# Activation sums of a fast-matmul feed-forward, made on TensorE instead of GpSimd

## What was changed

GpSimd no longer adds the parts. For each 128-row block c, TensorE makes a sum T by multiplying the high and the low parts of the quadrants in it with an identity or a minus identity matrix and accumulating in one PSUM bank (`t_item`); ScalarE and VectorE split the bank into high and low parts. In the first half all four sums are made so, in four banks, one block after another: 88 matmuls. In the second half T1 and T3 are (40 matmuls), and VectorE makes T2 and T4 from them in SBUF. In the second half products j = 0 and 1 are placed ahead of the first half's last down projection, and the making of T1 and T3 between its pieces 7 and 10; quadrants are loaded in another order, and the next weights' load ahead of the store of the output. A down projection may begin when three of the four hidden blocks are split. The first weights' sums of the feed-forward are made by GpSimd during self-attention.

```diff
+    def sums(self, pool, count):
+        kh = DC // 2
+        a11, a21, a22 = self.raw[:, 0, 0:kh, :], self.raw[:, 1, 0:kh, :], self.raw[:, 1, kh:DC, :]
+        self.nc.gpsimd.tensor_tensor(self.s_tmp[:, 0], a21, a22, ALU.add).then_inc(self.s_ready, 1)
+        wait(pool, self.s_ready, count + 1)
+        self.nc.gpsimd.tensor_tensor(self.s_tmp[:, 1], self.s_tmp[:, 0], a11, ALU.subtract).then_inc(self.s_ready, 1)
+        self.nc.gpsimd.tensor_tensor(a21, a11, a21, ALU.subtract).then_inc(self.s_ready, 1)
...
+            pool.wait_ge(weights.scaled, 2 * (HP + 1))
+            pool.wait_ge(weights.lo, 2 * (HP + 1))
+            weights.sums(pool, 0)
+            weights.last_sum(pool, 0)
...
+        minus_ident = sb("minus_ident", [P, P], F32R)
+        signs = (keep["ident_r"], minus_ident)
...
-        TS_OF = (0, 1, 3, 2)
-        t_place = lambda i, u, c: quadrant(1, u, c) if i == 1 else four(tz[:, (0, None, 1, 2)[i], u, c, :])
+        T1, T2, T4, T3 = range(4)
+        TERMS = (((1, 0), (0, 1)), ((3, 0), (1, 1), (0, 0)), ((2, 0), (3, 1), (1, 0), (0, 1)), ((3, 0), (1, 1)))
+        def t_place(i, u, c):
+            return quadrant(1, u, c) if i == T3 else four(tz[:, i, u, c, :])
+        def t_count(half, i, c):
+            if half == 0:
+                return 4 * c + i + 1
+            return 16 + {T1: 0, T3: 4, T2: 8, T4: 12}[i] + c + 1
+        def t_bank(half, i, c):
+            return four(ps[i if half == 0 else (2 + c) % 4][:, 0:BW])
+        T2_SUM = (gate[:, 2], gate[:, 3], tmp[:, 1], tmp[:, 2])
+        T4_SUM = (wd_raw[:, 0:BW], wd_raw[:, BW:2 * BW])
...
-                    for q, j in enumerate((0, 3, 1, 6)):
+                    for q, j in ((0, 0), (2, 1), (1, 3), (3, 6)):
                         sp.wait_ge(made, made_count(n - 1, 1, j))
...
+                    load_w(n, 0, half)
                     sp.wait_ge(added, n * ADDS)
                     sp.dma_start(dram["out"][0:HT, :].rearrange("(j p) d -> p j d", p=P), acc[:]).then_inc(out_done, 16)
-                    load_w(n, 0, half)
                     sp.wait_ge(out_done, 16)
                 else:
                     sp.wait_ge(zeroed, 2)
...
-            def sums(n, half, c):
-
-                out = sums_of(c)
-                if half and c < 2:
-                    for q in range(4):
-                        pool.wait_ge(zq_in[q], 32)
-                    pool.wait_ge(hid_lo, 4 * n)
-                    pool.wait_ge(wd_lo, 2 * n)
-                if not half and c == 1:
-                    pool.wait_ge(u_ready, 2)
-                wait(pool, tz_lo, 16 * half + 4 * (c - 1) if c >= 2 else 0)
-                for q in TS_OF:
-                    nc.gpsimd.tensor_tensor(out[q], quadrant(q, 0, c).bitcast(F32), quadrant(q, 1, c).bitcast(F32), ALU.add).then_inc(r_ready, 1)
+                for i in range(2):
+                    wait_alone(pool, weights.loaded[i], n * 32 + (16 * x + 16 * (HP + 1)), passed["pool"])
+                    nc.gpsimd.tensor_tensor(raw[:, i], raw[:, i], keep["ln2"][:].unsqueeze(2).to_broadcast([P, DC, P]),
+                                            ALU.mult).then_inc(weights.scaled, 1)
+                wait(pool, weights.scaled, n * 4 + (2 * x + 2 * (HP + 1)))
+                weights.sums(pool, n * 8 + 4 * x)
+                wait_alone(pool, w_lo, split_count(n, x, 0), passed["pool"])
+                weights.last_sum(pool, n * 8 + 4 * x)
             def step(n, k, half):
                 combine(n, 1)
...
+            def t_item(half, i, c):
+                if half == 0:
+                    wait(pe, tz_lo, t_count(0, i, c - 1) if c else 0)
+                else:
+                    for q, _ in TERMS[i]:
+                        pe.wait_ge(zq_in[q], 32)
+                    if i == T3:
+                        pe.wait_ge(tz_lo, t_count(1, T1, c))
+                out = t_bank(half, i, c).rearrange("p t n -> p (t n)")
+                for at, (q, minus) in enumerate(TERMS[i]):
+                    for u in range(2):
+                        last = nc.tensor.matmul(out, signs[minus][:], quadrant(q, u, c), start=(at == 0 and u == 0),
+                                                stop=(at == len(TERMS[i]) - 1 and u == 1))
+                last.then_inc(t_made, 1)
...
+                if fresh and not half and j < 4:
+                    pe.wait_ge(tz_lo, t_count(0, j, KH - 1))
                 for c in range(KH):
                     if fresh and j in (2, 3, 4, 5):
-                        pe.wait_ge(tz_lo, 16 * half + 4 * c + {4: 1, 3: 2, 2: 3, 5: 4}[j])
+                        pe.wait_ge(tz_lo, t_count(half, {4: T1, 3: T3, 2: T2, 5: T4}[j], c))
                     for i, (u, v) in enumerate(PASSES):
                         last = nc.tensor.matmul(out, slot(j, u)[:, c, :], moving(j, v, c), start=(c == 0 and i == 0),
                                                 stop=(extra is None and c == KH - 1 and i == 2))
...
-            def down(n, k):
-                wait(pe, wd_lo, n * 2 + 2)
-                wait(pe, hid_lo, n * 4 + 4)
-                for at in range(ADDS):
+            def down(n, k, steps=range(ADDS)):
+                for at in steps:
                     j, h = at // 2, at % 2
+                    if at == 0:
+                        wait(pe, wd_lo, n * 2 + 2)
+                        wait(pe, hid_lo, n * 4 + 3)
+                    if at == 6:
+                        wait(pe, hid_lo, n * 4 + 4)
                     wait(pe, added, n * ADDS + (at - 3))
                     for g in range(2):
                         for i, (u, v) in enumerate(PASSES):
...
             def first(n, half):
                 if half:
-                    down(n - 1, 1)
+                    product(n, 0, 0, 0, half, True)
+                    product(n, 0, 0, 1, half, True)
+                    down(n - 1, 1, range(0, 7))
+                    pe.wait_ge(p1_ready, n * 2 + 1)
+                    pe.wait_ge(ev, ev_count(n, 0, 1))
+                    for c in range(KH):
+                        t_item(half, T1, c)
+                    down(n - 1, 1, range(7, 10))
+                    for c in range(KH):
+                        t_item(half, T3, c)
+                    down(n - 1, 1, range(10, ADDS))
                 else:
-                    pe.wait_ge(u_ready, 7)
-                    transpose_u(1)
-                for j in range(7):
-                    if not half and j == 1:
-                        pe.wait_ge(uT_ready, 3)
-                        transpose_u(0)
+                    pe.wait_ge(minus_ready, 1)
+                    for c in range(KH):
+                        for i in range(4):
+                            t_item(half, i, c)
+                        if c == 1:
+                            pe.wait_ge(u_ready, 7)
+                            transpose_u(1)
+                    pe.wait_ge(uT_ready, 3)
+                    transpose_u(0)
+                    product(n, 0, 0, 0, half, True)
+                    product(n, 0, 0, 1, half, True)
+                for j in range(2, 7):
                     product(n, 0, 0, j, half, True)
                 for j in range(7):
                     product(n, 1, 0, j, half, False)
...
-            def t_high(n, half, c):
-                at = sums_of(c)
-                for i, q in enumerate((0, 1, 3, 2)):
-                    act.wait_ge(t_sub, 16 * half + 4 * c + i + 1)
-                    if half and c == 0 and i == 0:
-                        act.wait_ge(made, made_count(n - 1, 1, 6))
-                    nc.scalar.activation(t_place(i, 0, c), at[q], ACT.Copy).then_inc(tz_hi, 1)
+            def t_high(half, i, c):
+                if half and i in (T2, T4):
+                    act.wait_ge(t_sum, 2 * KH * (i == T4) + 2 * c + 2)
+                    source = four(T2_SUM[c] if i == T2 else T4_SUM[c % 2])
+                else:
+                    act.wait_ge(t_made, 4 * c + i + 1 if not half else 16 + KH * (i == T3) + c + 1)
+                    source = t_bank(half, i, c)
+                nc.scalar.activation(t_place(i, 0, c), source, ACT.Copy).then_inc(tz_hi, 1)
             def first(n, half):
                 if not half:
+                    nc.scalar.activation(minus_ident[:], keep["ident"][:], ACT.Copy, scale=-1.0).then_inc(minus_ready, 1)
                     nc.scalar.activation(mod, keep["attn_a"].rearrange("p t r -> p (t r)"), ACT.Tanh).then_inc(u_ready, 1)
-                    t_high(n, half, 0)
-                    for j in (2, 3, 4, 6):
-                        high(0, 0, j)
-                    act.wait_ge(zeroed, 2)
-                    for v in range(3):
-                        act.wait_ge(uT_done, v + 1)
-                        nc.scalar.activation(uT[0:3 * R, v], ps_d[v][0:3 * R, 0:BW], ACT.Copy).then_inc(uT_ready, 1)
-                    for c in range(1, KH):
-                        t_high(n, half, c)
+                    for c in range(KH):
+                        for i in range(4):
```

(173 more changed lines are left out.)

1 line of the change is left out of this document (removed).

## The computation

```python
# x: 8 x 224 x 1024 fp32, ctx_2048: 8 x 750 x 1024 fp32; all in fp32
x = x + cross_attention(layernorm(x), ctx_2048, mask)          # softmax(x c^T / sqrt(D)) c
h0 = layernorm(x)
attn = self_attention(rmsnorm(h0, ln1_w), Wq, Wk, Wv, Wo)      # causal, 16 heads of 64
mod = 0.1 * tanh(attn @ A)                                     # rank 16
h = rmsnorm(h0, ln2_w)
gate = silu(h @ W_in.T + mod * (h @ A) @ B)                    # W_in, W_up: 4096 x 1024
up = h @ W_up.T
x = x + h0 + (gate * up) @ W_down.T
```

## The kernel as it stood

| | before |
|---|---|
| median of three runs | 2751.94 us |
| the profiled execution | 2750.37 us |
| span of its trace | 2748.4 us |
| TensorE matmul busy | 2608.9 us (95%) |
| VectorE busy | 1846.3 us (67%) |
| ScalarE busy | 1050.9 us (38%) |
| GpSimd busy | 713.0 us (26%) |
| mean granted TensorE clock | 0.974 |

### Its profile

The page is one execution under the profiler, slowest core; times in us unless marked ns, Lnnn a source line. Parts: engine busy times, 40 slices in busy tenths (PEclk is TensorE's granted clock), DMA queues, the critical chain, the costliest instruction groups (busy, mean ns, idle before and its releaser), DMA issues.

```text
span 2748.4 us, 41623 instructions
## 1 busy us (share of the span) xinstructions
PE 2608.9 (95%) x13344; PEld 2307.2 (84%) x13344; DVE 1846.3 (67%) x3480; ACT 1050.9 (38%) x2036; POOL 713.0 (26%) x511
## 2 busy tenths in 40 slices
PE   6999997999999589999999999988999999999998
PEld 3888887998989478888888888867888888888887
DVE  4877764777767866666665666577666666666656
ACT  3655553665656332322232223323232323222321
POOL 0011012000000533232323242334332333333231
PEclk8999998999999799999999999999999999999999
DMA  7877779000010021121112111134111111111122
GB/s 247 252 241 244 237 220 298 23 24 24 24 45 2 20 109 63 55 69 47 64 52 69 59 58 53 64 134 178 63 55 67 50 62 54 69 47 62 54 69 77
DMA packets 90796, 254.49 MB, mean 93 GB/s; under 512 B 9334, under 2 KB 33878, under 8 KB 90686
## 3 DMA queue, kind: packets, MB, share of 16 engines
q1 hardware_dynamic: 85054, 227.44, 25.0%
q0 software_dynamic: 5632, 25.69, 2.7%
HBM read 218.98 MB, written 34.12 MB: 92 GB/s over the span
## 4 chain that ended last, share of the span: by engine, by line
PE 60%; DVE 3%; DMA 1%; POOL 1%; issue 1%; ACT 0%; SPq 0%; POOLq 0%; DVEq 0%
PE ps_d L1228 22%; PE ps_w L1209 10%; PE ps_z L1209 10%; PE ps_x L1209 9%; PE ps_y L1209 9%; DVE tz L1453 1%; DMA w_raw<-in_w_up 1%; DVE w L1359 0%; DMA z_first<-zT_dram 0%; PE ps_y L1217 0%; PE ps_w L1217 0%; POOL gate L1167 0%; DMA w_raw<-in_w_in 0%; DVE z_first L1453 0%; DVE out_acc L1400 0%
## 5 line engine op out<-in xcount | busy, mean ns | idle before, releaser
L1228 PE MATMUL ps_d<-wd,hid 128*128 128x512 f32 x2688 | 623.4, 393 | 16.8 <-DVE out_acc L1400 9.2
L1228 PEld LDWEIGHTS ps_d<-wd,hid 128*128 128x128 f32 x2688 | 509.2, 190 | 124.7 <-DVE out_acc L1400 10.1
L1143 POOL TENSOR_TENSOR w_raw<-w_raw,ln 128x1024 f32<-128x1024 f32 x128 | 241.1, 1904 | 827.9 <-DMA w_raw<-in_w_up 489.3
L1400 DVE TENSOR_TENSOR out_acc<-ps_d,out_acc 128x512 f32<-128x512 f32 x448 | 307.8, 688 | 167.4 <-PE ps_d L1228 163.5
L1271 ACT ACTIVATE wd<-wd_raw 128x1024 fp32r<-128x1024 f32 x64 | 67.9, 1062 | 565.4 <-PE ps_d L1228 467.7
L1359 DVE TENSOR_TENSOR w<-w_raw,w 128x512 fp32r<-128x512 f32 x257 | 203.8, 794 | 19.9 <-ACT w L1266 19.7
L1266 ACT ACTIVATE w<-w_raw 128x512 fp32r<-128x512 f32 x257 | 157.0, 623 | 128.8 <-POOL w_raw L1143 102.2
L1286 ACT ACTIVATE gate<-gate 128x448 f32<-128x448 f32 x128 | 73.9, 577 | 265.5 <-DVE gate L1371 265.5
L1153 POOL TENSOR_TENSOR w_raw<-w_raw,s_tmp 128x512 f32<-128x512 f32 x65 | 86.2, 1327 | 285.6 <-DVE w L1359 284.8
L431 PE MATMUL ps_s<-z_first 128*112 128x376 f32 x768 | 141.7, 341 | 5.4 <-DVE low L589 3.1
L461 PE MATMUL ps_r<-z_last,pT 128*112 128x512 f32 (+1 forms) x576 | 142.1, 406 | 1.8 <-DVE pT L575 1.8
(11 more groups left out here) (209 smaller groups left out, 5112.6 us busy)
## 6 DMA issues: line engine op xcount, KB each, us to landing
w_raw<-in_w_in SPq DMA_DIRECT2D x66, 512.0 KB, 4.2
w_raw<-in_w_up SPq DMA_DIRECT2D x64, 512.0 KB, 4.4
wd_raw<-in_w_down SPq DMA_DIRECT2D x64, 512.0 KB, 5.2
ctT_raw<-in_ctxT SPq DMA_DIRECT2D x64, 375.0 KB, 7.0
ctx_raw<-in_ctx SPq DMA_DIRECT2D x40, 512.0 KB, 7.6
zT_dram<-z_last POOLq DMA_DIRECT2D x16, 896.0 KB, 5.4
z_first<-zT_dram SPq DMA_DIRECT2D x16, 896.0 KB, 11.4
xa<-in_x SPq DMA_DIRECT2D x16, 448.0 KB, 8.1
```

What stands on the lines that cost most here:

```text
L1143: nc.gpsimd.tensor_tensor(raw[:, i], raw[:, i], keep["ln2"][:].unsqueeze(2).to_broadcast([P, DC, P]), ALU.mult).then_inc(weights.scaled, 1)
L1228: last = nc.tensor.matmul(ps_d[(2 * k + at) % 4][:], hid[:, g, u, j * P:(j + 1) * P], wd[:, g, v, h * 512:(h + 1) * 512], start=(g == 0 an ...
L1400: nc.vector.tensor_tensor(part, ps_d[(2 * k + at) % 4][:], part, ALU.add).then_inc(added, 1)
```

## Measured

The edit saved 1.2% of the run time.

The changed kernel takes 2719.45 us (median of four runs, 2709.56 to 2723.59) against 2752.66 us for the kernel before beside it: ratio 0.9877, 95% interval 0.9855 to 0.9899, so 28 to 40 us less. The profiled execution took 2723.59 us, its span is 2721.8 us (before 2748.4), TensorE is busy for 2630.0 us (97%; 2608.9), VectorE for 1809.6 us (1846.3), GpSimd for 665.3 us (713.0), and the mean granted clock is 0.982 (0.974).

The account below looks back on a forecast made before the run. TensorE was taken to bound the feed-forward, with steady steps unchanged and waits at the two half starts shortened. 2751.9 - 20 (first half) - 12 (second half) + 1 (self-attention) = 2721 us, range 2709 to 2735.

Parts of the forecast that it names:

- Both places: The two places where a half of the feed-forward begins and TensorE waits for activation sums from GpSimd and VectorE.
- The start of the first half, 20 us less: Feed-forward start to third product's end: 52.8 us, 26.4 of them one wait, becomes some 33 us.
- in each other's way: At both half starts, GpSimd and VectorE make the activation sums slowly and hinder each other; no separate size given.
- 33 us to the end of the third product: First half's start: 125 matmuls 27.0 us, small transposes about 4 us, starting at the half clock about 2 us.
- two rounds of transposes: First half's start: two rounds of small transposes on TensorE, about 4 us.
- The start of the second half, 12 us less: First half's last product to second half's fourth: 52.2 us becomes 40 us.
- the waits of 3.8 and 8.8 us: Second half's start: both removed, as early products fill the first and sums come between pieces of the down step.
- 40 matmuls for the sums, 8.6 us: Second half's start: identity matmuls the change adds on TensorE, 40 taking 8.6 us.
- The waits on VectorE's sums: Second half's start: 2 us left for TensorE's waits on VectorE's T2 and T4.
- give some of it back: Second half: next weights and output store lie closer behind, which may return some of the gain; no size given.
- GpSimd's weight sums inside self-attention, 1 us more: In self-attention, GpSimd's weight sums slow VectorE by about 1 us.
- The way to the other side: 128 added matmuls at half clock, 44 us, awaiting evictions; VectorE's chain holds second-half products: about 2760 us; slower 0.03.

## Review

### Why the prediction was right

It said 2721 us, faster; measured were 2719.45 us. Both places and both waits were named rightly. That the sum came out within 2 us is partly luck, since some of its terms were off in opposite directions (points 1 and 3).

1. **The start of the first half, 20 us less: right, 21.2 us.** The mechanism was that TensorE waits there for activation sums that GpSimd and VectorE make slowly and in each other's way, and that 88 identity matmuls cost TensorE less than the wait. VectorE was busy for 47.4 of 53 us and TensorE for 16.6; with the change TensorE is busy for 27.9 of 29 us and VectorE for 13.5. Doubling the 88 matmuls lengthened the stage by 16.0 us, so they are on the path and cost 0.18 us each there (0.216 was taken; in the trace they follow each other every 0.205 us). The forecast had 33 us to the end of the third product and 31.5 were measured: its two rounds of transposes took 2.6 us instead of 4. The old wait of 26.36 us ended with a copy by ScalarE that stood behind its work on the sums; moving that copy alone would have gained little, since VectorE finished the last sum at 970.8 us, as the wait ended.
2. **"In each other's way" is a large part of it, but how large is not settled.** With GpSimd's adds given to VectorE, and no sums on TensorE, the kernel became 9 us faster. With GpSimd's sums of the first weights also moved out of the stretch, the first half's start became 9.6 us shorter, and the feed-forward 15.1 us in the trace, where the changed kernel gains 21.2 and 32.6 us. That is somewhat under half, and it is a lower bound: in that kernel GpSimd's work on the next weights still stretched VectorE by 6.6 us, so for the first half's start the share of contention is some 16 of 21.2 us (an estimate from its rows). The timed kernels say 20.9 of 33.9 us (ratios 0.9924 and 0.9877), with intervals wide enough for a third as well as for nearly all. The rest comes from TensorE making the sums, which takes VectorE's part out, and from the new placement. TensorE's sums also end the contention, since VectorE then reads them from PSUM (rows at the end).
3. **The start of the second half, 12 us less: right in size, by errors that partly cancel.** The stretch that was priced, up to the fourth product, fell from 52.2 to 38.5 us, 13.7 less, with the waits of 3.8 and 8.8 us gone. The forecast counted 40 matmuls for the sums, 8.6 us; they are 32 and took 6.5 us, which is about what it came out too high by. The waits on VectorE's sums, for which it left 2 us, took 1.2. What was only said to "give some of it back", and had no term, measured 3.0 us, in the step behind. The output store and the residual's load (3584 KB each) are now issued at 1841.00 and 1852.67 us, 12.4 and 0.8 us ahead of the half's eighth product, instead of 18.3 and 7.0 us, so ScalarE waits for the down weights behind them until 1865.5 us, and TensorE waits 3.66 us on ScalarE's copy. Moving the down weights' load ahead of the residual's removed this wait, but a wait of 3.04 us for the next step's weights stood two products on. The net is 10.7 us.
4. **The placement of two products ahead of the down step, and of the sums between its pieces.** The forecast let it remove both waits, of 3.8 and 8.8 us. With the down step put back whole and first, the wait ahead of it was 2.63 us and the one of 8.8 us did not return, so the placement was not needed for that one: VectorE's sums no longer stand between its adds of the down step. A wait of 5.95 us on VectorE's sum T2 appeared instead. The start of the second half was then 11.0 us longer, but the step behind it 6.2 us shorter; the timed kernel took about 7 us more than the changed one, with overlapping intervals. The new order of the loads was not tried by itself.
5. **GpSimd's weight sums inside self-attention, 1 us more: not seen.** They run at 883.7 to 889 us, and TensorE is busy for all 20 us from 880 to 900. The feed-forward starts at 916.8 to 928.1 us in five kernels that have them and at 920.1 and 922.1 us in two that don't, so 1 us can't be told.
6. **The way to the other side, matmuls at the half clock as each waits for an eviction, did not occur.** The granted clock was 0.59 already from 915 to 925 us, at the end of self-attention, where TensorE was busy for 7.7 of 10 us; it was 0.51 from 928 to 934 us and 1.00 from 934 to 957 us, with the sums following each other. In the second half the sums ran at 1.00.

The main cause of the 33 us is thus that TensorE no longer waits at the two half starts for sums that VectorE made, slowed by GpSimd beside it; the trace puts 21.2 us of it at the first and 10.7 us net at the second.

### What to carry to other kernels

Where one engine's chain of adds starves TensorE and the operands lie in SBUF already, signed identity matmuls into PSUM can make the sums: price them at the matmul's own pace, and check that TensorE, not the evictions, sets it. Look also at what works beside the slow engine: here most of the first half's loss may have been that. When a wait in front of a burst of loads and stores is removed, price the burst too: here 3 of 13.7 us came back behind a store and a load of 3584 KB, and putting one load ahead mostly moved the wait to the next one.

### What the runs showed of the hardware

VectorE's instructions of 128x448 with two SBUF inputs took 1.55 us instead of 0.62 us beside GpSimd's adds, and 2.3 us beside its wide scaling. In the kernel before:

```profile
942.26 6.08 POOL L1167 TENSOR_TENSOR gate<-z_first 128x448 f32<-128x448 f32 x4
945.80 1.55 DVE L1445 TENSOR_TENSOR wd_raw<-ffn_tmp,wd_raw 128x448 f32<-128x448 f32 x1
950.00 0.62 DVE L1453 TENSOR_TENSOR z_first<-wd_raw,z_first 128x448 fp32r<-128x448 f32 x1
957.60 4.51 POOL L1143 TENSOR_TENSOR w_raw<-w_raw,ln 128x1024 f32<-128x1024 f32 x2
958.04 2.31 DVE L1453 TENSOR_TENSOR z_first<-gate,z_first 128x448 fp32r<-128x448 f32 x1
```

Two copies of 112x384 from SBUF to SBUF, with one input each, were stretched too, to 2.64 us together against 0.63. It is not always VectorE that loses: with the adds given to VectorE, its four adds at 925.86 us took 2.22 us, as without GpSimd, while GpSimd's instruction at 925.60 took 5.22 us, against a median of 1.30 for that instruction. VectorE's instructions with one input in PSUM were not stretched: in the changed kernel, with GpSimd at work from 1818.85 to 1826.6 us, the first two rows are GpSimd's and the others VectorE's.

```profile
1818.85 3.75 POOL L1174 TENSOR_TENSOR w_raw<-w_raw,ln 128x1024 f32<-128x1024 f32 x2 [22.01 <-DMA w_raw<-in_w_up]
...
1822.69 1.30 POOL L678 TENSOR_TENSOR s_tmp<-w_raw 128x512 f32<-128x512 f32 x1
1822.80 0.62 DVE L1495 TENSOR_TENSOR tz<-ps_w,tz 128x448 fp32r<-128x448 f32 x1 [0.19 <-ACT tz L1375]
...
1823.61 0.62 DVE L1495 TENSOR_TENSOR tz<-ps_x,tz 128x448 fp32r<-128x448 f32 x1 [0.19 <-ACT tz L1375]
```

So moving sums to PSUM also takes their splitting out of GpSimd's reach. The Trainium skill, "SBUF — State Buffer", section "SBUF: two separate sides", says that VectorE and GpSimd share a port pair by an exclusive lock, and that a VectorE instruction with two SBUF inputs takes part in it against a GpSimd instruction that reads SBUF. The trace agrees, both in the 1.55 us and in the 0.62 us of the rows above.
